# The feed-forward input's normalisation moves from POOL to ACT

## What was changed

The two passes of `ff_norm` leave POOL's list and stand in ACT's, behind the second value copy of the pair. POOL computed (x - mean) * rstd; ACT computes x * rstd + bias, and DVE makes the bias, -mean * rstd, in one product for both halves behind `root`. A new semaphore, `nmr_ready`, carries it. In the stage before, a semaphore on the value copies (`v_ready`), which DVE waited for once beside that of the gates, is dropped.

```diff
@@ -498,7 +498,7 @@
                     act.wait_ge(projected, 2 * g + a + 1)
                     x = PV[2 * (g % 2) + a][:, 0:2 * NW].rearrange("p (u n) -> p u n", n=NW)
                     r = slice(4 * g + 2 * a, 4 * g + 2 * a + 2)
-                    act.copy(V[:, r, :], x[:, :, 0:D]).then_inc(v_ready, 1)
+                    act.copy(V[:, r, :], x[:, :, 0:D])
                     act.copy(vq[:, r, :, 0:DK], x[:, :, KD:D].rearrange("p u (h j) -> p u h j", j=DK)).then_inc(vq_ready, 1)
                     act.activation(GB[:, r, :], x[:, :, D:NW], ACT.Sigmoid).then_inc(gb_ready, 1)
 
...
@@ -642,7 +642,6 @@
                 dve.tensor_tensor(Rf[:, (lo + 1) * D:(hi + 1) * D].rearrange("p (n k) -> p n k", k=DK),
                                   flat(xn)[:, lo * D:hi * D].rearrange("p (n k) -> p n k", k=DK),
                                   rn[:, lo * H:hi * H].unsqueeze(2).broadcast_to([P, n, DK]), ALU.mult).then_inc(r_ready, 1)
-            dve.wait_ge(v_ready, 2 * NG)
             dve.wait_ge(gb_ready, 2 * NG)
             step(dve.tensor_scalar(nbeta[:, :, :], GB[:, :, H:2 * H], -1.0, None, ALU.mult))
             dve.wait_ge(prev_ready, 1)
...
@@ -1211,19 +1211,6 @@
                 pool.tensor_tensor(x, x, mx[:, s % 2, 8:16].unsqueeze(2).broadcast_to([P, 8, HALF]), ALU.subtract)\
                     .then_inc(sm_shifted, 1)
 
-            def ff_norm(f):
-
-                if not is_group(f):
-                    return
-                s = 2 * f + 5
-                pool.wait_ge(rn_ready, norms_to(s))
-                if f > 0:
-                    pool.wait_ge(f_back, f)
-                for q in range(2):
-                    ins = pool.tensor_scalar(xn[:, q, :], xr[:, q, :], mv[:, q, 0:1], rn[:, s % 2, NQK + q:NQK + q + 1],
-                                             ALU.subtract, ALU.mult)
-                ins.then_inc(f_normed, 1)
-
             def p_norm(s, h):
 
                 if not is_block(s):
@@ -1255,7 +1242,6 @@
                 p_norm(2 * k - 7, 0)
                 x_low(k - 2)
                 p_norm(2 * k - 7, 1)
-                ff_norm(k - 5)
                 scale_table(2 * k - 3)
                 norm(2 * k - 5, 0)
                 add(2 * k - 5, 3)
@@ -1647,6 +1633,19 @@
                     act.wait_ge(f_normed, f)
                 act.copy(xr[:, :, :].rearrange("p q c -> p (q c)"), PS[0][:, 0:FG]).then_inc(f_copied, 1)
 
+            def ff_norm(f):
+
+                if not is_group(f):
+                    return
+                s = 2 * f + 5
+                act.wait_ge(nmr_ready, f + 1)
+                if f > 0:
+                    act.wait_ge(f_back, f)
+                for q in range(2):
+                    ins = act.activation(xn[:, q, :], xr[:, q, :], ACT.Identity, bias=nmr[:, q:q + 1],
+                                         scale=rn[:, s % 2, NQK + q:NQK + q + 1])
+                ins.then_inc(f_normed, 1)
+
             def norm_out(f):
 
                 if not is_group(f):
@@ -1729,6 +1728,7 @@
                 copy_v(2 * k + 3, 0)
                 square(2 * k + 4, 0)
                 copy_v(2 * k + 3, 1)
+                ff_norm(k - 1)
                 copy_p(2 * k + 1, 0)
                 norm_out(k - 1)
                 copy_p(2 * k + 1, 1)
@@ -1850,6 +1850,13 @@
                     dve.wait_ge(normed, 4 * s - 4)
                 dve.tensor_reduce(rn[:, s % 2, c], nt[:, c, 4:6], AX.X, ALU.mult).then_inc(rn_ready, 1)
                 norm_step()
+                f = group_with(s)
+                if f is not None:
+                    dve.wait_ge(rn_ready, norms_to(s))
+                    if f > 0:
+                        dve.wait_ge(f_normed, f)
+                    dve.scalar_tensor_tensor(nmr[:, :], mv[:, :, 0], -1.0, rn[:, s % 2, NQK:NN], ALU.mult, ALU.mult)\
+                       .then_inc(nmr_ready, 1)
 
             def half_of(s, h):
 
```

More of the change, by code:

```diff
@@ L218, in stage_a @@
         vq_ready = sem("a_vq_ready")
-        normed, r_ready, w_turned, wT_ready, turned, xT_ready, projected, v_ready, gb_ready = (
+        normed, r_ready, w_turned, wT_ready, turned, xT_ready, projected, gb_ready = (
             sem("a_normed"), sem("a_r_ready"), sem("a_w_turned"), sem("a_wT_ready"), sem("a_turned"),
-            sem("a_xT_ready"), sem("a_projected"), sem("a_v_ready"), sem("a_gb_ready"))
+            sem("a_xT_ready"), sem("a_projected"), sem("a_gb_ready"))
         rstd_ready, act_normed = sem("a_rstd_ready"), sem("a_act_normed")
@@ L1000, in stage_b @@
         ghalf = sb("ghalf", [P, 2])
+        nmr = sb("nmr", [P, 2])
         xh = sb("xh", [P, 2, FG], R32)
@@ L1053, in stage_b @@
             sem("p_turned"), sem("p_copied"), sem("pv_mm"), sem("ot_copied"), sem("wo_mm"), sem("attn_added"))
-        ff_step, ghalf_ready, var_ready = sem("ff_step"), sem("ghalf_ready"), sem("var_ready")
+        ff_step, ghalf_ready, var_ready, nmr_ready = sem("ff_step"), sem("ghalf_ready"), sem("var_ready"), sem("nmr_ready")
         f_turned, f_copied, f_normed, f_back, xnT_ready, up_mm, gelued, gated, down_mm, ff_added = (
```

## The program it belongs to

```python
for i in range(DEPTH):     # 6
    x = attn_layer(shift_tokens(x), Wqkv[i], q_scale[i], k_scale[i], Wo[i]) + x
    x = ffn_layer(shift_tokens(x), ln_g[i], ln_b[i], W1[i], b1[i], W2[i], b2[i]) + x

def ffn_layer(x, g, bln, W1, b1, W2, b2):
    mu = x.mean(-1, keepdims=True)
    var = ((x - mu) ** 2).mean(-1, keepdims=True)
    xn = (x - mu) / jnp.sqrt(var + 1e-05) * g + bln
    hg = xn @ W1 + b1
    a, gate = jnp.split(hg, 2, -1)
    return a * jax.nn.gelu(gate, approximate=False) @ W2 + b2
```

## Baseline

| | |
|---|---|
| time, median of 3 runs | 1058.6 us (1056.14 to 1064.15) |
| the profiled execution's own time | 1054.81 us |
| its span, slowest core | 1053.0 us (cores 1047.4 to 1053.0) |
| busy PE / DVE / POOL / ACT | 858.1 / 906.8 / 828.4 / 757.9 us |
| granted TensorE clock, mean of the slowest core | 0.905 |

### Profiler output for the unedited kernel

One profiled execution on the slowest core, in us unless ns is written; L12 is line 12 of the kernel. 1 busy time (PEld: TensorE's weight loads), 2 busy tenths in 40 slices (PEclk: granted clock), 3 DMA queues, 4 the chain that ended last, 5 costly groups with the idle time before them and its releaser, 6 DMA issues. The chain is left out here.

```text
span 1053.0 us, 34348 instructions; the slowest of 8 cores (1047.4 to 1053.0 us)
## 1 busy us (share of the span) xinstructions
PE 858.1 (81%) x13247; PEld 728.4 (69%) x13247; DVE 906.8 (86%) x2292; ACT 757.9 (72%) x1631; POOL 828.4 (79%) x819
## 2 busy tenths in 40 slices
PE   2233124699899999999999999999999899867696
PEld 2133013488788878788878888778888788755596
DVE  8997998799899998899988999889999899646534
ACT  4245233688789978788978988788888799755343
POOL 3985769799999998899999999889999899610010
PEclk9557555899999999999999999999999999988799
DMA  3002100061012122021222112211211121104000
GB/s 83 0 1 71 40 8 21 21 175 41 29 58 63 54 71 76 15 62 58 77 67 63 50 27 71 77 52 58 73 50 46 56 68 37 43 1 110 1 1 11
DMA packets 43005, 52.24 MB, mean 50 GB/s; under 512 B 5918, under 2 KB 29276, under 8 KB 42716
## 3 DMA queue, kind: packets, MB, share of 16 engines
q1 hardware_dynamic: 42844, 50.04, 16.3%
HBM read 24.07 MB, written 0.79 MB: 24 GB/s over the span
## 5 line engine op out<-in xcount | busy, mean ns | idle before, releaser
L1189 POOL TENSOR_TENSOR b_qk<-b_qk,b_m 128x512 f32<-128x512 f32 x192 | 245.8, 1286 | 6.9 <-DVE b_m L1804 6.8
L1198 POOL TENSOR_TENSOR b_qk<-b_qk,b_rn 128x512 f32<-128x512 f32 x192 | 199.4, 1050 | 2.6 <-DVE b_rn L1851 2.6
L1813 DVE TENSOR_REDUCE b_ss<-b_sq 128x8 f32<-128x512 f32 x192 | 128.2, 678 | 9.1 <-ACT b_sq L1519 8.4
L1626 ACT COPY b_PTz<-Z 64x512 f32<-64x512 f32 x192 | 111.3, 580 | 23.9 <-PE Z L1368 22.2
L1338 PE MATMUL Z<-zero_ident,b_qk 128*128 128x128 f32 x768 | 116.5, 280 | 2.6 <-issue 1.4
L1338 PEld LDWEIGHTS Z<-zero_ident,b_qk 128*128 128x128 f32 x768 | 94.4, 144 | 25.1 <-issue 3.9
L1233 POOL TENSOR_TENSOR b_Sm<-b_Sm,b_rinv 128x512 f32<-128x512 f32 x96 | 100.6, 1048 | 7.7 <-DVE b_rinv L1908 7.5
L1386 PE MATMUL PV_PO<-b_PTz,b_VS 128*64 128x64 f32 x1536 | 96.9, 226 | 1.7 <-ACT b_PTz L1626 1.3
L1400 PEld LDWEIGHTS PV_PO<-b_OT,b_wo 128*128 128x128 f32 x768 | 93.1, 192 | 4.9 <-ACT b_OT L1639 1.2
L1400 PE MATMUL PV_PO<-b_OT,b_wo 128*128 128x128 f32 x768 | 93.6, 275 | 1.2 <-ACT b_OT L1639 1.1
L1386 PE MATMUL PV_PO<-b_PTz,b_V 128*64 128x64 f32 x1536 | 93.5, 222 | 0.0
(11 more groups left out here) (377 smaller groups left out, 2757.1 us busy)
## 6 DMA issues: line engine op xcount, KB each, us to landing
b_VS<-b_V SPq DMA_DIRECT2D x96, 192.0 KB, 2.6
raw<-in_L_ffn_Wqkv_dram SPq DMA_DIRECT2D x48, 192.0 KB, 2.8
b_VS<-b_V SPq DMA_DIRECT2D x96, 64.0 KB, 2.5
b_wo<-in_L_ffn_Wo_dram SPq DMA_DIRECT2D x24, 128.0 KB
b_w<-in_L_ffn_W_dram SPq DMA_DIRECT2D x12, 170.5 KB
a_X<-in_L_attn_x_dram SPq DMA_DIRECT2D x2, 512.0 KB, 4.1
b_rot<-in_rot_dram SPq DMA_DIRECT2D x1, 1024.0 KB, 5.0
raw<-in_L_ffn_W_dram SPq DMA_DIRECT2D x4, 256.0 KB, 3.0
```

What stands on the lines that cost most here:

```text
L1189: pool.tensor_tensor(x, x, m2[:, c % 2, :], ALU.add).then_inc(summed, 1)
L1198: pool.tensor_tensor(x, x, rn[:, s % 2, 8 * c:8 * c + 8].unsqueeze(2).broadcast_to([P, 8, DH]), ALU.mult)\
L1626: ins = act.copy(PTz[r, h, :, :, :, u, :].rearrange("p c i b t -> p (c i b) t"), PT[h][r, :].rearrange("p (c t) -> p c t", t=WIN))
L1813: dve.tensor_reduce(ss[:, 8 * c:8 * c + 8, 0], sq[:, c % 2, :].rearrange("p (h d) -> p h d", d=DH), AX.X, ALU.add)\
```

## Expected

The prediction took POOL to bound the quick pairs and PE the long ones in the layer stage. Its terms, -6 + 10 - 4 us, summed to 0, giving 1058 us, range 1044 to 1071 us.

## Measured

Slower: a run takes 0.97% more time than it did.

| | before | after |
|---|---|---|
| time, median | 1058.59 us of 8 runs | 1084.57 us of 8 runs |
| the slower runs left out | six, 1056.14 to 1064.15 us | four, 1066.22, 1066.72, 1068.6, 1069.6 us |
| span of the profiled execution | 1053.0 us | 1064.4 us |

In four of the eight runs of after the cores of one die ran at a lower clock and took longer, which lifts the median to 1084.57 us, above the stated range of 1044 to 1071 us; what follows leaves such runs out. The ratio of after to before is then 1.0097, with a 95% interval of 1.0067 to 1.0128: about 10 us slower, where no change was forecast.

The account below looks back on a forecast made before the run.

Parts of the forecast that it names:

- POOL bounds the quick pairs, so relieving it brings 0.5 us in half of the 24 pairs: Layer stage: POOL limits the quick pairs and PE the long ones; relieving POOL gives 0.5 us per quick pair, -6 us.
- the 6 us charged for the quick pairs: Layer stage: gain expected from POOL's relief, 0.5 us in each of half the 24 pairs.
- the 4 us for waits that PE would be spared: Layer stage: gain of about 4 us because POOL's earlier results spare PE other waits.
- The rival that the prediction held strongest: Layer stage: POOL also lengthens long pairs; all pairs gain about 0.7 us, kernel 1041 us; faster by over 1%: chance 0.27.
- ACT finishes the normalisation late and PE stands up to 0.9 us: Transpose behind ACT's normalisation: PE may wait up to 0.9 us, partly hidden; charged 0.4 us in each of 24 pairs, +10 us.
- DVE's product, -mean * rstd, costs 0.15 us: Layer stage, each pair: the added small DVE product was estimated at 0.15 us net.
- The sum of zero: Whole kernel: -6 us for quick pairs, +10 us for ACT's lateness, -4 us for PE's spared waits, together 0.

## Review

### Why the prediction was wrong

**The main cause of the outcome.** The layer stage takes its blocks in pairs, and the shortest pairs of a core, the quick ones, are all equally long. Such a pair is paced by a loop from ACT over DVE and PE back to ACT, 29.55 us long. The change puts ACT's two passes, 0.77 us net, into ACT's part of it, between the first and the fourth square of a block, where ACT has no gap. The quick pair becomes 30.32 us, 16 us over 21 pairs. Two such passes alone, added at that place to the kernel before, made the quick pair 30.27 us and the kernel 1076.9 us; put ahead of the first square instead, into a stretch in which ACT stands about 1.7 us for PE, they cost nothing (29.55 us, 1057.4 us, ratio 1.0005). Of the 16 us, 5 came back in the long pairs, so the stage grew by 11 us and the kernel by 0.97%.

**POOL bounds the quick pairs, so relieving it brings 0.5 us in half of the 24 pairs: wrong.** This was read from POOL being busy 119.84 of 125 us and without a long gap in a pair of 29.78 us. But a full engine need not pace. With POOL's normalisation cut to 8 of 128 columns and nothing else changed, the quick pair stayed at 29.55 us and the kernel at 1056.0 us, ratio 0.9995. By itself what the change took from POOL was worth nothing, neither the 6 us charged for the quick pairs nor the 4 us for waits that PE would be spared. The rival that the prediction held strongest, all pairs quicker by 0.7 us and 1041 us, fell with it.

The Trainium skill, page "Perfetto Trace Analysis", section "Identifying the Most-Contended Engine", says to take the engine with the highest occupancy first. For the engines that it judges by busy time, POOL (119.84 of 125 us before) and DVE (117.29 us) would come ahead of ACT (108.49 us). This case's runs disagree for the question asked here: the least busy of them decided, because its work at one place lies in the loop. The same page's section "Optimization Strategy" says to look for the gaps of an engine and what ends them; the two gaps that matter here are 1.69 us of ACT and 0.36 us of DVE, and this is how the loop was found.

**ACT finishes the normalisation late and PE stands up to 0.9 us: right in the event, wrong in the price.** PE stood 0.58 us in most pairs. But PE's wait at that transpose is not on the path of the quick pair: with it taken away the quick pair was still 30.33 us. The step that failed is that ACT's 0.9 us was taken as partly hidden and charged with 0.4 us in each of 24 pairs. It should have been charged in full, 0.77 us measured, since ACT has no gap until the square for which DVE waits. Both ends of that stretch can be seen before the change, in ACT's gap at the first square and DVE's at the sum of the fourth.

**DVE's product, -mean * rstd, costs 0.15 us: mis-sized, and off the path.** No row of the trace before had shown the 0.15 us. The product took 0.55 us at the median and, in the first group, 4.54 us (4.0 to 4.3 us on the other cores). With the product left out, the quick pair stayed at 30.32 us and DVE's wait for ACT's squares grew from 12.6 to 19.3 us. Outside the quick pairs that one long product did cost: made by a reduce that reads one buffer it took 0.16 us, and the first pair, the mean of the eight cores, fell from 35.76 to 31.52 us. The kernel then took 1065.4 us, but with an interval of the ratio (1.0056 to 1.0132) that holds that of after too.

**The sum of zero** was -6 and -4 us for POOL and +10 us for ACT. All three terms missed to the same side: nothing came back from POOL, and ACT cost 16 us. The 5 us that came back in the long pairs were not foreseen, and it is luck that the miss was not larger by them. They go with fewer stops of PE, gaps of more than 1.2 us inside a block's scores in which it has no matmul: 3.1 per core against 6.1. In two kernels ACT's passes stand where the change puts them but PE does not wait for their result, once because they go into a spare buffer and once because PE transposes something else. Both take 1077 us, and PE stops 5.9 and 6.4 times. In two others PE waits for them as in after, with the product left out or made from one buffer; they take 1067.6 and 1065.4 us, and PE stops 4.4 and 3.8 times. That PE's short wait in each pair spares it longer stops is argued from these four, not shown: the first two differ from after in other things as well (POOL's load, the numbers that are turned), and no run gave PE such a wait in the kernel before.

### What to carry to other kernels

In a pipeline of engines that each work through a fixed list and are all 87 to 98% busy, ask which loop paces it before asking which engine is fullest: follow the last wait back from engine to engine until it closes on itself. Start to start, the steps of any closed round sum to the period, so the sum is no check; check each hand-over instead, that the waiting engine does wait for that result or that bank, and that the step is the same in every kernel. Work added between the event for which an engine waits and the event for which the next engine waits costs its full time, and work added in the gap ahead of it costs nothing up to the length of the gap (0.83 us in a gap of 1.7 us here), so the entry in the list matters more than the engine. Read the period of the steady state too: here it repeated within 0.05 us on all cores and told apart what whole times did not.

### What the runs showed of the hardware

**A DVE product of two elements can last as long as POOL's work beside it.** The timeline of after around the first group, DVE and POOL:

```profile
248.60 4.54 DVE L1858 SCALAR_TENSOR_TENSOR b_nmr<-b_mv,b_rn 128x2 f32<-128x2 f32 x1
249.14 0.76 POOL L1166 TENSOR_TENSOR b_tab<-b_rot,svec 128x256 f32<-128x256 f32 x1
249.83 1.07 POOL L1198 TENSOR_TENSOR b_qk<-b_qk,b_rn 128x512 f32<-128x512 f32 x1
250.83 1.28 POOL L1189 TENSOR_TENSOR b_qk<-b_qk,b_m 128x512 f32<-128x512 f32 x1
252.05 1.06 POOL L1198 TENSOR_TENSOR b_qk<-b_qk,b_rn 128x512 f32<-128x512 f32 x1
```

The product ends at 253.14 us, POOL's run of back-to-back instructions at 253.11. In ordinary pairs it starts inside a table product of POOL and ends with it:

```profile
502.58 0.74 POOL L1166 TENSOR_TENSOR b_tab<-b_rot,svec 128x256 f32<-128x256 f32 x1
502.78 0.56 DVE L1858 SCALAR_TENSOR_TENSOR b_nmr<-b_mv,b_rn 128x2 f32<-128x2 f32 x1
```

```profile
555.27 0.24 PE L1340 MATMUL PT_PS<-b_kT,b_qT 64*32 64x64 f32 x1 [2.21 <-issue]
555.55 0.66 PE L1354 MATMUL Z<-zero_ident,b_Sm 128*128 128x128 f32 x4
```

The windows view of after around it (stretch, length, busy time of PE, weight loads, DVE, ACT and POOL, granted clock, DMA share, GB/s):

```profile
554.00:555.00 1.00, 0.00 (x0) 0.00 (x0) 0.10 (x1) 0.00 (x0) 1.00 (x2) 1.00 0.00 0
...
557.00:558.00 1.00, 1.00 (x6) 0.98 (x5) 1.00 (x3) 0.95 (x3) 0.00 (x0) 0.50 0.00 0
558.00:559.00 1.00, 1.00 (x4) 0.76 (x3) 1.00 (x3) 0.94 (x2) 0.00 (x0) 0.50 0.08 16
...
560.00:561.00 1.00, 1.00 (x33) 0.98 (x32) 1.00 (x2) 0.98 (x2) 1.00 (x2) 1.00 0.00 0
```

PE stands in the middle of a block's 64 score matmuls, with DVE and ACT idle behind it; two microseconds later its granted clock is 0.50, the lower level of 1.2 GHz, and it is back at the full level by 560 us. On this core the pair around it took 33.41 us and the next 31.66 against 30.32, which makes about 4.4 us for one stop with what follows, by estimate, since these two pairs may be longer for other reasons too. The Trainium skill, page "TensorE: Matmul & The Clock Gate", section "What's actually happening", puts the granted clock down to how busy PE has been recently; the trace agrees, with the stop of 2.21 us ahead of the fall. What makes the stop is not in these traces. It comes in the scores at the same few places of the program on nearly all cores, and in after some of those places pass without it. By the estimate one stop costs as much as five or six quick pairs lose by the change. So a kernel's time can move against the sign of the edit: with PE's wait taken away the stops went from 3.1 to 6.4 and the kernel became 10 us slower.
